# A fused stack of four residual layers: the third stage's turn between images, reordered

**Profile.** One profiled execution on the slowest core, in us unless ns is written; L12 is line 12 of the kernel. 1 busy time (PEld: TensorE's weight loads), 2 busy tenths in 40 slices (PEclk: granted clock), 3 DMA queues, 4 the chain that ended last, 5 costly groups with the idle time before them and its releaser, 6 DMA issues.

```text
span 11605.2 us, 293145 instructions
## 1 busy us (share of the span) xinstructions
PE 10197.8 (88%) x121127; PEld 9029.9 (78%) x121127; DVE 8258.5 (71%) x13913; ACT 5931.6 (51%) x7185; POOL 3908.2 (34%) x3388
## 2 busy tenths in 40 slices
PE   7898967776999999999999999999999999999996
PEld 5777767776888888888888888888888888888884
DVE  7777733333677777777777777777777777777775
ACT  4666631112455555555555555555555555555553
POOL 0000000001444444444444444444444444444442
PEclk9999987776999999999999999999999999999996
DMA  8999989992011111111111111111111111111100
GB/s 205 241 240 241 241 197 236 236 231 63 21 35 33 34 34 34 32 42 32 32 35 35 32 35 33 34 35 34 35 32 36 38 32 33 34 35 32 35 22 17
DMA packets 666939, 903.58 MB, mean 78 GB/s; under 512 B 479698, under 2 KB 595266, under 8 KB 642434
## 3 DMA queue, kind: packets, MB, share of 16 engines
q1 hardware_dynamic: 635675, 664.91, 25.7%
q0 software_dynamic: 29952, 220.22, 5.2%
HBM read 547.41 MB, written 322.96 MB: 75 GB/s over the span
## 4 chain that ended last, share of the span: by engine, by line
PE 43%; DVE 13%; issue 8%; ACT 8%; POOL 3%; DVEq 0%; ACTq 0%; POOLq 0%; DMA 0%; SPq 0%
PE c_ps L1156 25%; PE c_ps L1218 5%; DVE c_xp L1680 3%; POOL c_cube L2003 2%; PE c_ps L1292 2%; PE c_ps L1202 2%; PE c_ps L1186 2%; PE c_ps L1231 2%; ACT c_sq L1470 2%; ACT c_xp L1416 2%; PE c_ps L1239 1%; DVE c_s L1781 1%; ACT c_sq L1478 1%; PE c_ps L1279 1%; DVE c_tn L1673 1%
## 5 line engine op out<-in xcount | busy, mean ns | idle before, releaser
L1156 PE MATMUL c_ps<-c_xp,c_wst 128*128 128x224 f16 x45696 | 4894.6, 264 | 318.1 <-DVE c_xp L1680 218.0
L1156 PEld LDWEIGHTS c_ps<-c_xp,c_wst 128*128 128x128 f16 x45696 | 4351.5, 98 | 772.4 <-issue 315.8
L2003 POOL TENSOR_TENSOR c_cube<-c_sq,c_qk 128x896 f32<-128x896 f32 x448 | 939.2, 2117 | 2219.3 <-ACT c_sq L1470 2219.3
L638 PE MATMUL b_ps<-b_wt,b_xt 64*64 64x64 f32 x12768 | 729.4, 285 | 328.9 <-DVE b_xt L613 185.5
L1680 DVE TENSOR_TENSOR c_xp<-c_tn,c_xp 128x1080 f16<-128x1080 f32 (+1 forms) x560 | 784.3, 1412 | 290.9 <-ACT c_xp L1416 289.5
L638 PEld LDWEIGHTS b_ps<-b_wt,b_xt 64*64 64x64 f32 x12768 | 711.7, 169 | 346.5 <-issue 346.1
L1979 POOL TENSOR_TENSOR c_xr<-c_sm,c_xr 128x448 f32<-128x448 f32 x448 | 710.5, 1586 | 689.6 <-DVE c_xr L1698 689.6
L1416 ACT ACTIVATE c_xp<-c_tn 128x1080 f16<-128x1080 f32 (+1 forms) x560 | 581.1, 1057 | 706.8 <-DVE c_tn L1673 702.7
L1712 DVE TENSOR_TENSOR c_qk<-c_ps,c_bqk 128x512 f32<-128x512 f32 (+1 forms) x896 | 556.7, 621 | 528.2 <-PE c_ps L1218 491.6
L1403 ACT ACTIVATE c_tn<-c_xr,c_nrm 64x448 f32<-64x448 f32 (+2 forms) x800 | 910.0, 1141 | 27.0 <-DVE c_xp L1680 12.7
L1965 POOL TENSOR_TENSOR c_tn<-c_tn 128x224 f32<-128x224 f32 (+1 forms) x480 | 352.8, 735 | 1643.3 <-ACT c_tn L1403 1301.2
(11 more groups left out here) (166 smaller groups left out, 17365.6 us busy)
## 6 DMA issues: line engine op xcount, KB each, us to landing
b_wt<-in_L_conv_weight SPq DMA_DIRECT2D x28, 4096.0 KB, 42.5
a_xc<-in_x SPq DMA_DIRECT2D x64, 1568.0 KB, 21.8
x<-a_x1s POOLq DMA_DIRECT2D x64, 1568.0 KB, 11.7
a_xh<-x SPq DMA_DIRECT2D x64, 1568.0 KB
out<-c_xr SPq DMA_DIRECT2D x448, 224.0 KB, 3.1
c_xr<-x SPq DMA_DIRECT2D x192, 448.0 KB, 3.4
b_xs<-xf SPq DMA_DIRECT2D x28, 2048.0 KB, 23.8
yf<-b_ys POOLq DMA_DIRECT2D x112, 512.0 KB, 9.8
```

The lines of the kernel that those rows point to most:

```text
L638: ins = pe.matmul(ps[C * half:C * half + 2 * B, 4 * half + g % 4, at:at + C], xt[rows, u, f, 1 - r:3 - r].rearrange("p r b -> p (r b)"), w ...
L1156: ins = pe.matmul(sums(c, p), wst[:, ws, pr, FIRST_TAP[p] + k].rearrange("p q o -> p (q o)"), xp[:, xs, PLANE[kind] + f, row:row + CROWS, ...
L2003: pool.tensor_tensor(cube[:, :, k].rearrange("p q r c -> p r q c"), sq[:, :, :, k], qk[:, :, :, k], ALU.mult).then_inc(done, 1)
```

**Old kernel.**

| what | us |
|---|---|
| median of 3 runs (lowest, highest) | 11607.0 (11600.54, 11622.02) |
| the profiled execution, its span | 11606.86, 11605.2 |
| TensorE, weight loads, busy | 10197.8 (88%), 9029.9 (78%) |
| VectorE, ScalarE, GpSimd busy | 8258.5 (71%), 5931.6 (51%), 3908.2 (34%) |
| convolution's products, L1156, busy | 4894.6 |
| GpSimd's residual adds, L1979 and L1983, mean of one | 1.586 and 1.576 |
| VectorE's low part of a plane chunk, L1680, mean of one | 1.412 |
| one VectorE add of 128x448 f32, L1638 at 6246.28 us | 0.62 |

**Computes.**

```python
x = x + _L0_conv_ref(_gn(x), L0_conv_weight, L0_conv_alpha)   # sign(x), 3x3
x = x + _L1_conv_ref(_gn(x), L1_conv_weight)                  # rfft2, complex weights, irfft2
x = x + _L2_conv_ref(_gn(x), L2_conv_weight, L2_conv_bias)    # 7x7, padding 3
x = x + _L3_conv_ref(_gn(x), qkv_w, qkv_b, proj_w, proj_b, scale, pos_enc, dwc_w, dwc_b)

def _gn(v, G=32, eps=1e-5):
    g = v.reshape(B_, G, C_ // G, H_, W_)
    ...  # mean and variance of each group over its channels and all pixels
    return ((g - m) / jnp.sqrt(s + eps)).reshape(v.shape)
```

**Modification.** The residual adds of an image's last chunk move from GpSimd to VectorE (`add_products`) and stand around the low part of plane chunk 2. At an odd image chunk 2 is split: its three edge rows are written first, with semaphores of their own, and its four ring rows later (`high_rows`, `low_rows`). In the turn the plane work of VectorE and ScalarE is put between the last attention row's operations, the zero rows of chunk 0 are written ahead of the norm, and GpSimd does chunk 3's differences before the attention's add. The statistics' product on TensorE comes after 80 products of an image in place of 70. In every attention row the second low part goes behind the masking of the keys' products. In row 5 some copies of the first inverse transform go earlier.

```diff
@@ -876,7 +876,7 @@
 AHEAD = 112
 FIRST_PIECES = (24, 40, 56, 72, 90, 138, 196, 204)
 STAT_BANK = 2
-FIRST_STATS_AT = 70
+FIRST_STATS_AT = 80
 ROW5_PE = ((14, 0), (26, 0), (38, 0), (56, 0), (92, 0), (92, 2), (92, 10), (92, 12))
 ROW6_PE = ((14, 0, 0), (15, 0, 0), (16, 0, 0), (16, 2, 0), (16, 4, 0), (16, 8, 0), (16, 10, 72), (16, 12, 80))
 TURN_PE = (112, 180, 200)
@@ -970,7 +970,7 @@
             u_done u2_done s2_done q3_done k3_done u6_done s6_done ratio_at ratio_done f_done scaled dwc_done qt_done qt_taken
             kv_done kvm_done num_done den_done inv_done ones x2_stats mul_done att_done turned_back back_taken
             proj_done o2_done xo_done dw_taken bn3_done x2_copied x2_put
-            c1_turned x1_end x2_moved tn_cleared""".split()
+            c1_turned x1_end x2_moved tn_cleared edge_high edge_low""".split()
         s = type("Semaphores", (), {n: sem(n) for n in names})
         block = keep.enter_context(nc.Block())
 
@@ -1148,7 +1148,10 @@
                             pe.wait_ge(s.t_taken, NT * (chunk - 1) + min(p + 3, NT))
 
                     elif c == 0 and p == 0 and i == 3 * taps:
-                        pe.wait_ge(s.lo_done, n * NCH + 3)
+                        if odd:
+                            pe.wait_ge(s.edge_low, n + 1)
+                        else:
+                            pe.wait_ge(s.lo_done, n * NCH + 3)
 
                     ws, xs = ((0, 0), (0, 1), (1, 0))[part]
                     row = (CROWS * c + ODD_AT * odd) % RING + pr
...
@@ -1397,7 +1400,8 @@
                     act.wait_ge(s.x2_moved, 16 * (n + 1))
 
                 halves = HALF_ROWS[0:1] if k < EARLY else HALF_ROWS
-                zero_rows(k, HALF_ROWS if k == 0 else halves)
+                if k:
+                    zero_rows(k, halves)
                 for to, of, first in halves:
                     a, b = max(lo, first), min(hi, J + first)
                     ins = act.activation(pad_put(k)[to, :, a - lo:b - lo], pad_get(odd)[of, :, a - first:b - first],
@@ -1410,12 +1414,22 @@
                 act.wait_ge(s.padded, n * NCH + (k + 1))
                 if k >= 6:
                     act.wait_ge(s.prod_done, (n * A7 + ((k - 6) // 2 + 1)) * NP)
-                elif k == (2 if odd else 4) and above_zero(n):
+                elif k == (3 if odd else 4) and above_zero(n):
                     act.wait_ge(s.prod_done, n * A7 * NP)
+                if k == 2 and odd:
+                    (at, rows), (edge, few) = ring(k, odd)
+                    act.activation(xp[:, 0, :, edge:edge + few].rearrange("p k j w -> p k (j w)"),
+                                   tn[:, k % 2, 0:9, 0:few].rearrange("p k j w -> p k (j w)"), ACT.Copy).then_inc(s.edge_high, 2)
+                    return
                 for at, rows in ring(k, odd):
                     ins = act.activation(xp[:, 0, :, at:at + rows].rearrange("p k j w -> p k (j w)"),
                                          tn[:, k % 2, 0:9, 0:rows].rearrange("p k j w -> p k (j w)"), ACT.Copy)
                 ins.then_inc(s.hi_done, 1)
+
+            def high_rows(n):
+                act.wait_ge(s.prod_done, n * A7 * NP)
+                act.activation(xp[:, 0, :, 0:ROWS].rearrange("p k j w -> p k (j w)"),
+                               tn[:, 0, 0:9].rearrange("p k j w -> p k (j w)"), ACT.Copy).then_inc(s.hi_done, 1)
 
             def window_rows(l, a, odd):
 
...
@@ -1476,11 +1490,12 @@
                 act.wait_ge(s.k3_done, l + 1)
                 act.wait_ge(s.s2_done, l + 1)
                 act.activation(sq[:], cube[:].rearrange("p q k r c -> p r q k c"), ACT.Square).then_inc(s.u6_done, 1)
+                middle()
                 if a < A7 - 1:
                     window_rows(l + 1, a + 1, odd)
-                middle()
                 act.wait_ge(s.ratio_done, l + 1)
                 act.activation(fac[:], fac[:], ACT.Sqrt).then_inc(s.f_done, 1)
+                between()
                 act.wait_ge(s.qt_done, l + 1)
                 if above_zero(l):
                     act.wait_ge(s.num_done, l)
...
                     padded_chunk(0, 0, k)
                     high_part(0, 0, k)
 
             def turn(n, odd, attention):
+                act.wait_ge(s.c2_done, CHUNKS * (n + 2))
+                zero_rows(0, HALF_ROWS)
                 deviation(2 * n + 1)
                 padded_chunk(n + 1, 1 - odd, 0)
                 padded_chunk(n + 1, 1 - odd, 1)
                 take_b(n, A7 - 1, True)
                 take_b(n, A7 - 1, False)
+                high_part(n + 1, 1 - odd, 0)
                 if attention:
                     turned(n * A7 - 1)
-                high_part(n + 1, 1 - odd, 0)
                 high_part(n + 1, 1 - odd, 1)
                 padded_chunk(n + 1, 1 - odd, 2)
                 if attention:
                     give(n * A7 - 1)
                 padded_chunk(n + 1, 1 - odd, 3)
                 high_part(n + 1, 1 - odd, 2)
+                if not odd:
+                    high_rows(n + 1)
                 deviation(2 * n + 2)
                 act.wait_ge(s.rstd_done, 2 * n + 3)
                 window_rows(n * A7, 0, odd)
...
@@ -1557,10 +1578,11 @@
 
                         def end():
                             if more and a == A7 - 2:
-                                take_c1(nxt, ROW5_C1[2:])
+                                take_c1(nxt, ROW5_C1[3:])
                             middle(a, ROW6_COPIES[2])
 
-                        attend((n - 1) * A7 + a, a, 1 - odd, lambda: begin(a), lambda: middle(a, ROW6_COPIES[1]), high, end)
+                        attend((n - 1) * A7 + a, a, 1 - odd, lambda: begin(a), lambda: middle(a, ROW6_COPIES[1]),
+                               lambda: take_c1(nxt, ROW5_C1[2:3]) if more and a == A7 - 2 else None, high, end)
                 else:
                     for c in range(A7 - 1):
                         take_b(n, c, True)
...
@@ -1675,12 +1697,26 @@
             def low_part(n, odd, k):
                 if k >= NCH:
                     return
+                if k == 2 and odd:
+                    (at, rows), (edge, few) = ring(k, odd)
+                    dve.wait_ge(s.edge_high, n + 1)
+                    dve.tensor_tensor(xp[:, 1, :, edge:edge + few].rearrange("p k j w -> p k (j w)"),
+                                      tn[:, k % 2, 0:9, 0:few].rearrange("p k j w -> p k (j w)"),
+                                      xp[:, 0, :, edge:edge + few].rearrange("p k j w -> p k (j w)"), ALU.subtract
+                                      ).then_inc(s.edge_low, 2)
+                    return
                 dve.wait_ge(s.hi_done, n * NCH + (k + 1))
                 for at, rows in ring(k, odd):
                     ins = dve.tensor_tensor(xp[:, 1, :, at:at + rows].rearrange("p k j w -> p k (j w)"),
                                             tn[:, k % 2, 0:9, 0:rows].rearrange("p k j w -> p k (j w)"),
                                             xp[:, 0, :, at:at + rows].rearrange("p k j w -> p k (j w)"), ALU.subtract)
                 ins.then_inc(s.lo_done, 1)
+
+            def low_rows(n):
+                dve.wait_ge(s.hi_done, n * NCH + 3)
+                dve.tensor_tensor(xp[:, 1, :, 0:ROWS].rearrange("p k j w -> p k (j w)"),
+                                  tn[:, 0, 0:9].rearrange("p k j w -> p k (j w)"),
+                                  xp[:, 0, :, 0:ROWS].rearrange("p k j w -> p k (j w)"), ALU.subtract).then_inc(s.lo_done, 1)
 
             def take_t(n, odd, c, p):
                 chunk = n * A7 + c
@@ -1699,6 +1735,18 @@
                                                    here, ALU.mult, ALU.add)
                 ins.then_inc(s.t_taken, 1)
 
+            def add_products(n, odd, half):
+                chunk = n * A7 + A7 - 1
+                here = phases(xr, odd, A7 - 1)[:, 2 * half:2 * half + 2]
+                apart = lambda t: t.rearrange("p (j i) -> p j i", j=CROWS)
+                dve.wait_ge(s.t_taken, NT * chunk + HALVES * (half + 1))
+                dve.tensor_tensor(here, apart(sm[:, half]).unsqueeze(1).to_broadcast([P, 2, CROWS, QW]), here, ALU.add
+                                  ).then_inc(s.added, 1)
+                dve.wait_ge(s.added, 2 * chunk + (half + 1))
+                ins = dve.tensor_tensor(here, bs[:, 0:2].rearrange("p f (j i) -> p f j i", j=CROWS), here, ALU.add)
+                if half:
+                    ins.then_inc(s.x3_done, 1)
+
             def x3_stats(n, odd, c):
                 dve.wait_ge(s.x3_done, n * A7 + (c + 1))
                 for g in range(2 * c, 2 * c + 2):
@@ -1786,12 +1834,12 @@
                 dve.tensor_tensor(fac[:, :, 0], fac[:, :, 0], s6[:, :, 0], ALU.mult)
                 dve.tensor_tensor(fac[:, :, 1], fac[:, :, 1], s2[:, :, 1], ALU.mult).then_inc(s.ratio_done, 1)
                 pad("low", 0)
+                late(2)
                 dve.wait_ge(s.f_done, l + 1)
```

(33 more changed lines are left out.)

**Estimate beforehand.** TensorE was taken to set the third stage's pace, waiting mostly for VectorE. The turn's 155 us and the mask's 30 made 185 us, about 1.6%, giving 11425 us, 8 times in 10 between 11360 and 11520.

**Outcome.** The edit saved 1.8% of the run time.

The changed kernel takes 11400.87 us (median of 4 runs, 11395.43 to 11409.07), the kernel before 11614.51 us beside it (11600.54 to 11625.41): a ratio of 0.9818, 95% interval 0.9803 to 0.9832. That is 213.6 us faster, where the sum had come to 185.

The account below looks back on a forecast made before the run.

Parts of the forecast that it names:

- the sum: Third stage: 155 us from the turn and perhaps 30 us from the mask, together 185 us, about 1.6%.
- TensorE sets the third stage's pace: Third stage: TensorE, 88% busy over the whole span, sets the pace and waits there mostly for VectorE.
- the mask: Attention rows: masking ahead of the second low part gives perhaps 30 us of the numerator's 107.3 us of waits.
- the turn: Between images: 13.8 us a pair lost to low-part waits, about 10 gained, over 15.5 pairs 155 us.
- row 5: Reordered first-inverse copies: counted as nothing, because their chain on ScalarE stays as long.
- about 10 us a pair: Turn: what is left as gain of 13.8 us a pair after some waiting comes back at the first projection.
- 1 to 3 us of waiting that comes back: Turn, first projection: attention norm's statistics end last behind the adds, so some 1 to 3 us of waiting returns.
- the two low parts of 4.78 us: Odd image's turn: two low parts beside GpSimd's adds took 4.78 us, where the mean of one is 1.41.
- The residual adds on VectorE: Turn: four adds come to VectorE at an estimated 2.5 us, from its 0.62 us for an add that size.
- The way to a slower end: First attention row: VectorE becomes the pace, turn gains lost and some 2 us an image more, 11670 us; slower 0.04.

**Why the prediction came right, and which of its terms did not.**

**The verdict and the time were right.** I forecast 11425 us, between 11360 and 11520; it is 11400.87, by a ratio of 0.9818 (0.9803 to 0.9832) to before. That TensorE sets the third stage's pace held: of 217.7 us that this stage became shorter by the traces, 180.7 were TensorE's idle time and 37.0 its busy time, the same products at a higher granted clock. But the sum of 185 us came right by terms that missed in opposite directions, and that is luck: of the mask, the turn and row 5, put at 30, 155 and nothing, each alone on the kernel before gave 134.5, 53 and 32 us, which together are near the whole 213.6.

**The main cause is the mask, which I put at 30 us: it is 134.5 us.** In each attention row VectorE masks the keys' products, on which TensorE's numerator waits, and does the low halves of two chunks of the convolution's planes. With one line moved, the mask ahead of the second low part, the kernel before took 11468.4 us instead of 11602.94, 63% of the change's 213.6 us. VectorE does its work in program order, and the low part waited for ScalarE's high copies. In one row whose planes are written twice VectorE stood 2.02 us idle, during which the mask's input became ready, then worked 2.79 us on the low parts ahead of it, and the numerator waited 3.04 us. The convolution waits for that low part only at its chunk after next. The prediction had 107.3 us of these waits before it and took less than a third, without giving a reason. All but 1.8 us of them went for good, and more than they: TensorE's idle time in the third stage fell by 97.5 us and its busy time by 45.0, since the products behind such a wait had run at a lowered clock (0.75 over 6.7 us behind the 3.04 us one). Rows 3 and 4, and row 1 of an odd image, fell to the 30.9 us of the rows that never waited.

**The turn, which I put at 155 us, is 53 us.** The turn is the stretch from an image's last convolution chunk to its first attention row. The step that failed is that, of 13.8 us that TensorE waits there for low parts in a pair of images, "about 10 us a pair" would be gained. The waits did fall, by 171 us in all, but the first projection came at 18.50 us after the image before where it had come at 18.82 (even), and at 18.48 for 22.14 (odd). The waits lay beside another chain, from the last chunk's sums over its residual adds to its statistics and the normalized windows, which was nearly as long. In the old even turn the statistics were ready for TensorE 12.51 us after the image before, in the new one 13.56 us; so 5.59 us of waits for low parts became 6.46 us of waits, 1.94 of them still for low parts. In the odd turn they were ready after 15.32 us and now after 13.32, and there the turn did gain. I had counted 1 to 3 us of waiting that comes back; at an even image it was all. Alone on the kernel before, the three edge rows written ahead of the four ring rows gave 34 us, at odd images, and the new order of the turn's work 27 us, mostly at even ones. A reading in the prediction was wrong as well: the two low parts of 4.78 us at an odd image ran beside GpSimd's residual adds for their first 0.85 us only, and then beside its attention add of 3.11 us, which the change leaves on GpSimd.

**The residual adds on VectorE, put at 2.5 us a turn, took 6.1 us.** The step that failed was to price them by a lone add of 0.62 us with an input in PSUM. In the one turn where GpSimd had no work beside them the four took 3.96 us; over all 31 turns, nearly all with GpSimd at work at the same moment, they took 6.1 in the mean, the two kinds of add 1.095 and 1.953 us. With only these adds put back on GpSimd the changed kernel took 11350.41 us, 40 to 50 us less than with them on VectorE, so this part of the change is a loss inside a gain. The adds stand in the chain that ends the turn, and with them on GpSimd the statistics' product of one even turn came 12.53 us after the image before in place of 13.61. Yet that lead went into other waits: TensorE's idle time in the third stage fell by 5.0 us only, its busy time by 42.2, so nearly all of the gain is a higher granted clock. Why the clock held better stays open. The Trainium skill, in "SBUF — State Buffer", section "SBUF: two separate sides", says that the port pair which GpSimd and VectorE's operations with two SBUF inputs share is locked by one for its whole instruction; the trace agrees, with an add of 2.73 us on VectorE beside GpSimd's attention add where one alone took 0.99. The same skill's "GPSIMD Engine Reference", section "3.1 Elementwise — side-by-side cycle accounting", has an add about twice as slow on GpSimd as on VectorE; here, side by side with other work, the two were as long (6.0 and 6.1 us for four), and the measurement decides.

**Row 5, put at nothing, is 32 us.** In row 5 the groups of the first inverse transform's products are copied out by ScalarE and VectorE, and I said that ScalarE's chain to the fourth of its groups stays as long. It does: in one row its end came 27.07 us after the numerator of the row ahead, and 26.99 with the copies alone put earlier. What failed is that this chain settles the row. A wait of up to 2.1 us for the first group that VectorE turns stood beside it; with that group turned ahead of the keys' scaling the wait fell from 62.8 to 15.2 us over the span, and when the fourth copy came, TensorE had 32 products left in place of 64. TensorE waited 88.1 us less in the third stage, of which 50.7 were lost again to a lower clock.

**The way to a slower end** that I named, VectorE becoming the pace of the first attention row, did not come: row 0 with the turn became 2.64 and 3.40 us shorter.

**What to carry to other kernels.**

Before moving work between engines, look in each engine's list for an operation that many wait for, standing behind one whose reader is far off and whose input comes late; swapping those two lines was worth more here than the whole reworked turn. A wait removed counts only if the next chain to the same point is shorter: write down when each of the chains would end, not only the one that shows. Price an operation that moves to VectorE by one with the same operands, and by its length beside GpSimd's work at that moment. And split every gain into TensorE's idle and busy time before naming its cause: with the adds back on GpSimd the waits that one could see had moved, and the time had come from the clock.

**What the runs showed of the hardware that was not expected.**

TensorE often paid for a wait twice, once in the wait and once in the clock after it. In the kernel before, the granted clock around the 6.11 us wait of the odd turn, by windows (start and end, length, busy time and products, granted clock, DMA share, GB/s):

```profile
6268.00:6273.00 5.00, 4.87 (x48) 1.00 0.03 7
6273.30:6279.30 6.00, 0.00 (x0) 0.76 0.00 0
6279.30:6283.40 4.10, 4.07 (x24) 0.52 0.48 112
6283.50:6287.80 4.30, 4.30 (x45) 1.00 0.52 162
```

In the 4.1 us after the wait the clock was 0.52, near the lower level of 1.2 GHz, and 22 products took 4.17 us, where 42 at the full 2.4 GHz right after took 4.32. After the 2.71 us wait of the changed kernel's even turn it stayed at 1.00; in its odd turn it fell to 0.67 over 5.2 us, after a shorter wait of 2.19 us. So the length of the wait alone does not settle it, and what does was not run:

```profile
5948.70:5952.10 3.40, 3.40 (x34) 1.00 0.45 164
...
6208.80:6214.00 5.20, 5.11 (x36) 0.67 0.35 125
```

And even a VectorE operation on one element of each partition can stretch beside GpSimd: with the adds on GpSimd, the last step of the statistics took 1.44 us where it takes 0.21 in the changed kernel, and ended with GpSimd's attention add. The copy of one element just ahead of it (L1624), beside the same add, took 0.15 us as elsewhere:

```profile
6169.85 2.07 POOL L2047 TENSOR_TENSOR c_xr<-c_kvm,c_xr 128x896 f32<-128x896 f32 x1
...
6170.51 1.44 DVE L1625 SCALAR_TENSOR_TENSOR c_st<-c_mv 128x1 f32<-128x1 f32 x1
```
